# Attention on eight cores: the small operations between score tiles, cut and placed behind odd tiles

**Profiler page.** The page is one execution under the profiler, slowest core; times in us unless marked ns, Lnnn a source line. Parts: engine busy times, 40 slices in busy tenths (PEclk is TensorE's granted clock), DMA queues, the critical chain, the costliest instruction groups (busy, mean ns, idle before and its releaser), DMA issues.

```text
span 4002.9 us, 65376 instructions; the slowest of 8 cores (3966.1 to 4002.9 us)
## 1 busy us (share of the span) xinstructions
PE 3793.8 (95%) x25653; PEld 1558.7 (39%) x25800; DVE 2110.4 (53%) x2541; ACT 1595.9 (40%) x1924; POOL 38.2 (1%) x76
## 2 busy tenths in 40 slices
PE   7969999999999999999999999999989999999999
PEld 3434444444333333333333333333334444444444
DVE  6634454443677777777777777777742201111010
ACT  3333222221555655555656656655610302112030
POOL 0000000000000000000000000000000000000000
PEclk9979999999999999999999999999999999999999
DMA  6554333232202002020110201002043101010000
GB/s 182 168 168 148 105 101 100 90 111 95 96 28 80 28 7 75 28 80 28 49 42 22 74 28 73 21 24 77 21 137 103 63 22 43 11 53 11 32 0 32
DMA packets 112954, 265.53 MB, mean 66 GB/s; under 512 B 6544, under 2 KB 72208, under 8 KB 106256
## 3 DMA queue, kind: packets, MB, share of 16 engines
q1 hardware_dynamic: 102288, 211.01, 15.8%
q0 software_dynamic: 10368, 50.34, 3.8%
HBM read 181.63 MB, written 79.69 MB: 65 GB/s over the span
## 4 chain that ended last, share of the span: by engine, by line
PE 74%; DVE 9%; issue 8%; DMA 4%; ACT 4%; SPq 1%; DVEq 0%; ACTq 0%; POOL 0%; POOLq 0%
PE ps_wa L500 8%; PE ps_wb L500 8%; PE ps_wa L536 7%; PE ps_av L550 6%; PE ps_wc L550 6%; PE ps_wc L627 6%; PE ps_wa L612 5%; PE ps_wb L612 5%; PE ps_wb L536 5%; DVE alo L793 4%; PE ps_x L560 3%; PE ps_wc L560 3%; ACT a L954 3%; PE ps_av L627 3%; PE ps_x L627 3%
## 5 line engine op out<-in xcount | busy, mean ns | idle before, releaser
L793 DVE SCALAR_TENSOR_TENSOR alo<-a 128x1024 bf16<-128x1024 f32 x1024 | 1210.1, 1215 | 434.1 <-ACT a L954 434.1
L954 ACT ACTIVATE a<-ps_wa,consts 128x1024 f32<-128x1024 f32 x512 | 570.5, 1114 | 724.0 <-PE ps_wa L536 724.0
L954 ACT ACTIVATE a<-ps_wb,consts 128x1024 f32<-128x1024 f32 x512 | 567.2, 1108 | 0.2 <-PE ps_wb L536 0.2
L973 ACT ACTIVATE hh_sb<-ps_wa,b1cs 128x512 bf16<-128x512 f32 x64 | 44.0, 687 | 634.9 <-PE ps_wa L612 634.9
L827 DVE SCALAR_TENSOR_TENSOR hl_sb<-h32b,hh_sb 128x512 bf16<-128x512 f32 x128 | 88.6, 692 | 358.1 <-ACT h32b L975 358.1
L550 PE MATMUL ps_wc<-a,vph 128*64 128x512 bf16 x1024 | 208.4, 403 | 50.0 <-DVE alo L793 50.0
L550 PE MATMUL ps_av<-a,vph 128*64 128x512 bf16 x1024 | 207.8, 401 | 39.9 <-DVE alo L793 39.9
L536 PE MATMUL ps_wa<-qph,kth 64*128 64x512 f16 x1024 | 200.9, 389 | 1.9 <-ACT a L954 1.4
L550 PE MATMUL ps_wc<-a,vpl 128*64 128x512 bf16 x1024 | 202.0, 389 | 0.0
L550 PE MATMUL ps_av<-a,vpl 128*64 128x512 bf16 x1024 | 201.1, 387 | 0.0
L536 PE MATMUL ps_wb<-qph,kth 64*128 64x512 f16 x1024 | 195.3, 377 | 4.2
(11 more groups left out here) (158 smaller groups left out, 6153.2 us busy)
## 6 DMA issues: line engine op xcount, KB each, us to landing
xnat<-x_all POOLq DMA_DIRECT2D x32, 512.0 KB, 4.5
wt<-W1T POOLq DMA_DIRECT2D x8, 2048.0 KB, 10.3
wt<-W2T POOLq DMA_DIRECT2D x32, 512.0 KB, 4.8
wt<-W1T SPq DMA_DIRECT2D x8, 2048.0 KB, 14.8
wt<-W2T SPq DMA_DIRECT2D x32, 512.0 KB, 3.5
wst<-w_qkv SPq DMA_DIRECT2D x12, 1024.0 KB, 6.4
kscr_hi<-stg_h SPq DMA_DIRECT2D x16, 512.0 KB, 3.0
kscr_lo<-stg_l SPq DMA_DIRECT2D x16, 512.0 KB, 4.3
```

The source lines that it names most:

```text
L793: e.scalar_tensor_tensor(out=alo[T % 4][:], in0=a32[T % 4][:], scalar=1.0 / HALF_UP, in1=a32[T % 4][:].bitcast(BF16)[:, 1:2048:2], op0=ALU ...
L954: e.activation(out=a32[T % 4][:], in_=ps_s[T % 2][:], func=AF.Exp, scale=1.0 / (QKS * QKS), bias=exp_bias).then_inc(s_exp, 1)
L973: e.activation(out=hh_sb[:, ft * CH:(ft + 1) * CH], in_=hslots[ft % 4], func=AF.Relu, bias=b1c[:, ft:ft + 1])
```

**Old kernel.**

- time, median of 3 runs: 4014.46 us (3992.9 to 4081.64)
- profiled execution: 4004.76 us, span of its slowest core 4002.9 us
- busy: TensorE 3793.8 us (95%), VectorE 2110.4 (53%), ScalarE 1595.9 (40%)
- attention stage: 1020 to 2934 us; TensorE busy 1818.44, VectorE 1461.43, ScalarE 1136.15 us of 1914
- TensorE waited for alo before the values (line 550): 50.0 us in 47 waits and 39.9 us in 49 waits
- one reciprocal of 128x128 (line 776): 0.95 us
- product, low part of attnT (lines 781, 787): 0.68 us each
- one exponential (line 954): 1.11 us; two per pair of tiles
- quantiser waited for a load (line 766): 10.8 us in 4 waits, all on W1

**Computes.**

```python
xn = _layernorm(x, axis=-1)
x = x + _L0_attn_ref(xn, ...) + _L0_ffn_ref(xn, ...)

# attention
qkv = x @ w_qkv                       # split into 16 heads of 64
qn = q / max(norm(q), EPS); kn = k / max(norm(k), EPS)
attn = softmax(einsum('bhid,bhjd->bhij', qn, kn) * exp(min(logit_scale, log 100)))
out = einsum('bhij,bhjd->bhid', attn, v)      # then @ w_out + b_out

# feed-forward, d_ff = 4096
def _quantize(W):
    gamma = jnp.mean(jnp.abs(W))
    return jnp.clip(jnp.round(W / (gamma + EPS)), -1.0, 1.0)
h = relu(x @ _quantize(W1).T + b1)
out = h @ _quantize(W2).T + b2
```

**Patch.** The quantiser's piece becomes three parts: the comparison of all 1024 columns, then the second operation in two halves of 512 columns, each behind a tile of its own (kt 17, 19, 21 and 25, 27, 29; before, both operations stood behind kt 12 and kt 26). The semaphore v_q2 now counts halves. The four reciprocals go from behind kt 3, 4, 5, 6 to behind kt 3, 5, 7, 9, the product from kt 7 to 11, the low part of attnT from kt 9 to 15. On ScalarE the copy of the sums goes from kt 1 to kt 3 and the high part of attnT from kt 8 to kt 13.

```diff
-    QPIECE = {32 * u + kt: 2 * u + j for u in range(NU) for j, kt in enumerate((12, 26))}
+
+    QUANT_AT = {}
+    for j, kt0 in enumerate((17, 25)):
+        for part in range(3):
+            QUANT_AT[kt0 + 2 * part] = (j, part)
...
-                        e.wait_ge(v_q2, n)
+                        e.wait_ge(v_q2, 2 * n)
                         e.wait_ge(d_q2st, 16 * i)
                     e.dma_start(out=wt[:, 0:w], in_=src).then_inc(d_q2ld, 16)
                 if cols.stop == w:
-                    e.wait_ge(v_q2, n + 1)
+                    e.wait_ge(v_q2, 2 * (n + 1))
                     e.dma_start(out=dst, in_=wqt[:, 0:w]).then_inc(d_q2st, 16)
...
-        def quantise(n):
+        def quantise(n, part):
 
             i, cols = quant_piece(n)
             rc = rcol1 if i < 8 else rcol2
-            e.wait_ge(d_q2ld, 16 * (i + 1))
-            if i >= 1:
-                e.wait_ge(d_q2st, 16 * i)
-            e.tensor_scalar(out=wqt[:, cols], in0=wt[:, cols], scalar1=rc[:, 1:2], scalar2=None,
-                            op0=ALU.is_lt, saturate=False).then_inc(v_qa, 1)
-            e.wait_ge(v_qa, n + 1)
-            e.scalar_tensor_tensor(out=wqt[:, cols], in0=wt[:, cols], scalar=rc[:, 0:1], in1=wqt[:, cols],
-                                   op0=ALU.is_gt, op1=ALU.subtract, saturate=False).then_inc(v_q2, 1)
+            if part == 0:
+                e.wait_ge(d_q2ld, 16 * (i + 1))
+                if i >= 1:
+                    e.wait_ge(d_q2st, 16 * i)
+                e.tensor_scalar(out=wqt[:, cols], in0=wt[:, cols], scalar1=rc[:, 1:2], scalar2=None,
+                                op0=ALU.is_lt, saturate=False).then_inc(v_qa, 1)
+            else:
+                half = slice(cols.start + 512 * (part - 1), cols.start + 512 * part)
+                e.wait_ge(v_qa, n + 1)
+                e.scalar_tensor_tensor(out=wqt[:, half], in0=wt[:, half], scalar=rc[:, 0:1], in1=wqt[:, half],
+                                       op0=ALU.is_gt, op1=ALU.subtract, saturate=False).then_inc(v_q2, 1)
...
-            if u >= 1 and 3 <= kt <= 6:
-                rden_piece(u - 1, kt - 3)
-            if u >= 1 and kt == 7:
+            if u >= 1 and kt in (3, 5, 7, 9):
+                rden_piece(u - 1, (kt - 3) // 2)
+            if u >= 1 and kt == 11:
                 product(u - 1)
-            if u >= 1 and kt == 9:
+            if u >= 1 and kt == 15:
                 attn_low(u - 1)
-            if T in QPIECE:
-                quantise(QPIECE[T])
+            if kt in QUANT_AT:
+                j, part = QUANT_AT[kt]
+                quantise(2 * u + j, part)
...
             e.activation(out=den_sb[:], in_=ps_den[u % 2], func=AF.Copy).then_inc(s_den, 1)
+
+        def evacuate_av(u):
             e.activation(out=av_sb[:], in_=ps_avs[u % 2], func=AF.Copy).then_inc(s_av, 1)
...
             if u >= 1 and kt == 1:
                 evacuate(u - 1)
-            if u >= 1 and kt == 8:
+            if u >= 1 and kt == 3:
+                evacuate_av(u - 1)
+            if u >= 1 and kt == 13:
                 attn_high(u - 1)
         evacuate(NU - 1)
+        evacuate_av(NU - 1)
         attn_high(NU - 1)
```

**Estimate beforehand.** TensorE was taken to bound the attention stage, from 1020 to 2934 us. Gains of 82 + 24 + 6 = 112 us off the profiled 4004.76 gave about 3892 us, range 3865 to 3932 us.

**Outcome.** New time over old: 0.9698, so faster.

The kernel takes 3893.4 us after the change (median of 7 executions); the ratio to the time before is 0.9698, 95% interval 0.9671 to 0.9724. The profiled execution went from 4004.76 to 3890.5 us. Executions in which one die ran at a lower clock are left out of the ratios; where too few others were left for a ratio, the profiled execution stands in its place.

What follows compares the result with a forecast made beforehand.

Steps and rivals of the forecast that it cites:

- The quantiser's term: Attention stage: quantiser's operations between an even tile and its odd one lose 1.29 us, 64 times, 82 us.
- TensorE's 89.9 us of waiting: TensorE's profiled waiting for alo before the change, which the forecast said its 82 us for the quantiser fits.
- The turn's term: Four reciprocals, product and low part run back to back on VectorE: 0.79 us lost in each of 31 units, 24 us.
- the second copy's term: At each unit's start: moving the second evacuation may return 0.2 us per unit, 6 us.
- each part fits the 1.07 us gap behind an odd tile: VectorE: parts of 0.75, about 0.64, 0.95 (reciprocal) and 0.68 us fit its free time per pair; both losses all but vanish.
- The risk named, a late reload of the quantiser's buffer: 16 units quantising W2: 0.9 us spare; late loads could stall VectorE 5 us each, 80 us; with missed reciprocals, 3985 us.

**Why the forecast time came out, and which steps behind it failed.**

**The main cause.** For each score tile VectorE makes a remainder (the low part alo), and TensorE needs it before it multiplies the tile's values. Before, VectorE ran the quantiser's two operations in one block between an even tile's remainder and its odd one. Rows of before, VectorE's odd remainder behind such a block and TensorE's matmul that waited for it:

```profile
2012.14 3.49 DVE L793 SCALAR_TENSOR_TENSOR alo<-a 128x1024 bf16<-128x1024 f32 x3
...
2013.51 0.42 PE L550 MATMUL ps_wc<-a,vph 128*64 128x512 bf16 x2 [1.09 <-DVE alo L793]
```

The block started at 2010.08, where the odd remainder would have started, so it pushed the remainder back by 2.06 us. In the kernel after, TensorE starts on the odd tile's values 0.96 us after the odd remainder's end. A remainder that comes late is taken up 0.15 us after its end (here it ends at 2013.36, the matmul starts at 2013.51). So about 0.8 us of a push are free, and the rest is lost: the two pairs of tiles took 8.15 us instead of 6.86, 1.29 us too many, 64 times. With this quantiser alone put back into the new kernel, the attention stage grew from 1791.6 to 1878.2 us, 86.6 of the 114.3 us that the change brought; with the end-of-unit work alone put back it grew by 23.1 us.

**The time.** 3892 us were forecast, from 112 us of gain in three terms: 82 for the quantiser's block, 24 for the work at a unit's turn, 6 for moving ScalarE's second copy. The kernel took 3893.4 us, and its profiled execution gained 114.3 us. The two large terms hold. The third failed, and about as much came from waits for loads that the sum left out: that the total fits to 2 us is luck.

**The quantiser's term, 82 us from 64 times 1.29: right, but not all that went.** Put back, the quantiser cost 86.6 us at the median core. Beside the push, VectorE waited for W1 loads with the old places (10.8 us in 4 waits on the slowest core before, 7.1 with the quantiser put back, none after). The forecast had these waits in its rows and put them at nothing without a reason. On the two cores that had none of them with the quantiser put back, the stage grew by 80.5 and 82.5 us, the forecast's 82; on the core with most, 9.4 us, by 95.4. So at the median core the loads made some 5 us of the 86.6, an estimate from these differences. The forecast also held its 82 us against TensorE's 89.9 us of waiting, which was no check: those 96 waits hold the turn's as well (77.4 us in 65 waits with the quantiser alone put back, 8.2 us in 32 with the turn alone).

**The turn's term, 24 us from 31 times 0.79: right.** The turn is the work that closes a unit: the four reciprocals, the product and the low part of attnT. They stood behind tiles 3 to 7 and 9, one push on the next with no gap between to absorb it; put back, they cost 23.1 us in the stage, 0.80 us in a unit.

**The step that failed: the second copy's term, 0.2 us per unit, 6 us. It brought nothing.** Moving ScalarE's copy of the sums shortened the pair of tiles 0 and 1 from 3.77 to 3.43 us and lengthened the next from 4.15 to 4.48. Both carry the one thing that stayed, TensorE's matmul that spreads the denominators; the two pairs together take 7.92 us before and 7.91 after. The time that the copy freed in one pair was lost in the next. No run moved the copy alone; with it and the rest of the turn put back, the two pairs took 3.77 and 4.15 us again. The 6 us too many here and the loads left out, some 5 us too few, pull the sum in opposite directions.

**The step "each part fits the 1.07 us gap behind an odd tile": true, but not the condition.** The gap is VectorE's idle time in an undisturbed pair of tiles. The half operation took 0.75 us, not the 0.64 forecast, and still fitted; the 0.95 us reciprocals left 0.20 us. The gap is the test for causing no delay at all. What costs time is only a delay beyond what TensorE leaves, and the runs show that either half of the change, the cutting or the move, would have done nearly all for the quantiser. The same three parts behind even tiles: stage 1791.0 us against 1791.6, no loss (push 0.66 us). The uncut piece behind an odd tile: it overruns the gap and pushes the next pair by 0.91 us, 0.1 beyond what is free, and the stage grows by 7.1 us, where the old place cost 86.6. The comparison and the uncut second operation behind two even tiles (pushes of 0.66 and 1.20 us): the stage grows by 25.4 us, 0.40 for each piece, as a free push of 0.8 us had foretold. So it is the length of one push that counts, measured against the slack of the consumer; cutting shortens a push, and behind an odd tile some 1.1 us of the work falls into VectorE's idle time.

On cutting, the Trainium skill, Perfetto Trace Analysis, section Optimizing Scalar/DVE Operations, says that where VectorE or ScalarE aren't saturated but cause bubbles on other engines, "breaking up instructions may allow work to be completed sooner". The trace agrees: VectorE was busy 53% of the span, TensorE waited 89.9 us for it, and with the three parts, behind odd or even tiles, it waits 0.6 us or less. But the uncut piece in the other place loses only 7.1 us, so here cutting was sufficient and hardly necessary.

**The risk named, a late reload of the quantiser's buffer: it came, but small.** The forecast feared stalls of some 5 us in each of 16 units, from a longest landing time of 21.6 us. That one was a load of W1, with four times the bytes; the loads of W2, where the risk lay, took 15.4 us at most on that core, and 17.4 after the change on any core. In the unit shown the load was down 5.3 us after the piece's end, as forecast, with 0.8 us to spare. VectorE waited for W2 in one or two of 32 loads on six of the 8 cores (1.1 to 2.8 us in all) and never on two; on the slowest core the worst unit took 56.48 us where 55.89 is usual, 0.6 us in the whole stage.

**What to carry to other kernels.**

For work on an engine that is not the bottleneck, measure the slack: from the end of the operation that the bottleneck needs to the moment when it uses the result. A piece of side work costs only by how far it pushes that operation beyond this slack (here 0.66 us cost nothing, 0.91 us cost 0.12, 1.20 us cost 0.40, 2.06 us cost 1.29, with a slack of 0.8). Either a shorter piece or a place with idle time behind it keeps the push within it; pieces in successive places add up until a gap absorbs them (the turn's lost 0.79 us in each unit).

Two terms of a sum that fail in opposite directions make a good total (here 6 us too many for a copy, some 5 us too few for loads), so check the terms in the trace after, not the total alone.

**What the runs showed of the hardware that was not expected.**

Cutting cost little: the second operation takes 1.28 us for 1024 columns and 0.75 for 512, not half (0.64 had been estimated), so two halves take 0.22 us more. The Trainium skill, VectorE: DVE Perf Modes, section The TRN2 errata, says that operations reading SBUF pay a fixed extra latency per instruction. The trace fits this, with 0.22 us for one instruction more, but no run here shows how much of that is this latency.

A push is shorter than the duration in the profile: with the parts behind even tiles the comparison of 0.75 us delayed the remainder behind it by 0.66 us (2004.29 to 2004.95). The next operation, which needs nothing of it, starts 0.09 us before its end. In the quantiser's old block the second operation waits for the comparison's result, and there it starts 0.86 us after the comparison (2010.08 to 2010.94), 0.11 us after its end.

A late remainder is taken up 0.15 us after its end: TensorE's matmul started at 2013.51 behind an end at 2013.36 before, and at 2020.27 behind 2020.12 with the uncut piece behind an odd tile. This is why 0.96 us of slack gave only some 0.8 us of free push.
